# Counting edges in a graph layer: one compare marks pairs of entries, in place of sum, sum, mark and sum

**Profiler page.** One profiled execution on the slowest core, in us unless ns is written; L12 is line 12 of the kernel. 1 busy time (PEld: TensorE's weight loads), 2 busy tenths in 40 slices (PEclk: granted clock), 3 DMA queues, 4 the chain that ended last, 5 costly groups with the idle time before them and its releaser, 6 DMA issues.

```text
span 998.1 us, 7342 instructions
## 1 busy us (share of the span) xinstructions
PE 941.1 (94%) x2401; PEld 427.1 (43%) x2401; DVE 869.4 (87%) x412; ACT 833.5 (84%) x537; POOL 150.3 (15%) x94
## 2 busy tenths in 40 slices
PE   8999999997999979999899979999799997999985
PEld 5544444443444434443344434444344443444432
DVE  1599999995999959999599987999599995999945
ACT  5898988978799697996989969898789969899690
POOL 0000000061000700016000340005200070000701
PEclk9999999998999989999899999999899998999988
DMA  9997978886787857889578894888768795887200
GB/s 344 427 414 280 343 288 326 301 319 227 298 313 282 329 207 297 336 301 336 207 281 316 314 345 169 336 301 315 267 250 335 265 347 199 320 319 285 107 12 22
DMA packets 38132, 281.48 MB, mean 282 GB/s; under 512 B 2912, under 2 KB 19680, under 8 KB 21728
## 3 DMA queue, kind: packets, MB, share of 16 engines
q1 hardware_dynamic: 29200, 276.90, 73.2%
q10 hardware_dynamic: 8912, 4.33, 1.5%
HBM read 277.02 MB, written 4.19 MB: 282 GB/s over the span
## 4 chain that ended last, share of the span: by engine, by line
ACT 44%; issue 19%; DVE 15%; POOL 14%; PE 6%; ACTq 1%; DMA 0%; DVEq 0%; POOLq 0%; SPq 0%
ACT ring L351 21%; ACT ring L354 18%; DVE ring L434 7%; POOL rstd L255 4%; DVE pair_sum L448 4%; PE accT L607 3%; POOL rstd L265 3%; ACT norm_sb L240 2%; ACT norm_sb L233 2%; DVE ring L432 2%; PE turned L585 2%; POOL newton L263 2%; POOL newton L261 2%; POOL var L253 2%; PE accT L594 1%
## 5 line engine op out<-in xcount | busy, mean ns | idle before, releaser
L607 PE MATMUL accT<-ring,v_sb 128*128 128x512 f32 x2048 | 899.4, 601 | 38.8 <-ACT ring L354 38.8
L607 PEld LDWEIGHTS accT<-ring,v_sb 128*128 128x128 f32 x2048 | 393.2, 193 | 532.8 <-issue 487.2
L354 ACT ACTIVATE ring<-ring 128x4096 f32<-128x4096 f32 x128 | 461.6, 3618 | 54.5 <-DVE ring L434 51.9
L448 DVE TENSOR_TENSOR pair_sum<-ring 128x4096 bf16<-128x4096 f32 x64 | 282.8, 4419 | 79.8 <-issue 69.7
L351 ACT ACTIVATE ring<-ring 128x4096 f32<-128x4096 f32 x80 | 288.4, 3605 | 5.8 <-ACT norm_sb L240 4.6
L434 DVE SCALAR_TENSOR_TENSOR ring<-ring 128x4096 f32<-128x4096 f32 x48 | 212.1, 4419 | 17.5 <-DMA ring<-adj_tiles 17.5
L432 DVE TENSOR_SCALAR ring<-ring 128x4096 f32<-128x4096 f32 x80 | 181.7, 2288 | 8.4 <-DMA ring<-adj_tiles 8.4
L271 POOL TENSOR_TENSOR neg_mean<-row_sum,pool_const 128x8 f32<-128x8 f32 x7 | 7.9, 1133 | 695.4 <-ACT norm_sb L226 695.4
L454 DVE TENSOR_TENSOR four_sum<-pair_sum 128x2048 bf16<-128x2048 bf16 x64 | 78.4, 1225 | 2.2
L240 ACT ACTIVATE norm_sb<-y_sb,shift,rstd 128x128 f32<-128x128 f32 x56 | 22.3, 481 | 64.2 <-POOL shift L277 64.2
L466 DVE TENSOR_TENSOR marks<-marks,mark 128x2048 bf16<-128x2048 bf16 x56 | 68.6, 1225 | 1.9
(11 more groups left out here) (35 smaller groups left out, 147.3 us busy)
## 6 DMA issues: line engine op xcount, KB each, us to landing
ring<-adj_tiles SPq DMA_DIRECT2D x128, 2048.0 KB, 7.8
v_sb<-xT SPq DMA_DIRECT2D x16, 256.0 KB, 10.5
x_sb<-x SPq DMA_DIRECT2D x8, 512.0 KB, 8.4
out<-norm_sb ACTq DMA_DIRECT2D x7, 512.0 KB, 5.0
out<-norm_sb ACTq DMA_DIRECT2D x2, 256.0 KB, 2.3
wg_sb<-w_gcn ACTq DMA_DIRECT2D x1, 64.0 KB, 2.2
wp_sb<-w_proj SPq DMA_DIRECT2D x1, 64.0 KB, 2.1
ident<-identity ACTq DMA_DIRECT2D x1, 64.0 KB, 5.6
```

Of the source, the lines that this page charges most:

```text
L354: nc.scalar.activation(ring[:, t % R, :, :], ring[:, t % R, :, :], ACT.Tanh).then_inc(filtered, 1)
L448: nc.vector.tensor_tensor(pair_sum[:, :, :], tiles[:, :, 0, :], tiles[:, :, 1, :], ALU.add).then_inc(paired, 2)
L607: last = nc.tensor.matmul(accT[:, parity, a, :], v_sb[:, t, c * D:(c + 1) * D], ring[:, t % R, c, a * BANK:(a + 1) * BANK], start=(t == 0 ...
```

**Timings so far.**

| what | value |
|---|---|
| time, median of three runs (lowest, highest) | 999.64 us (998.24, 1000.22) |
| profiled execution, one of the same kernel: its span | 998.1 us |
| PE busy / DVE busy / ACT busy / POOL busy | 94% / 87% / 84% / 15% |
| mean granted TensorE clock | 0.970 |
| DVE `pair_sum`, 128x4096 bf16 from f32, x64 | 4419 ns each |
| DVE `four_sum`, 128x2048 bf16, x64 | 1225 ns each |
| DVE `mark`, 128x2048 bf16, x56 | 694 ns each |
| DVE `marks` add, 128x2048 bf16, x56 | 1225 ns each |
| ACT waits for POOL `shift` ahead of normalising, 7 times | 64.2 us in all |
| ACT waits for DVE's squaring (L434), 30 times | 51.9 us in all |
| PE matmuls of L607 wait for ACT, 7 times | 38.8 us in all |
| DVE waits ahead of `pair_sum` (written down as issue), 8 times | 69.7 us in all |

**Task.**

```python
h2       = tanh(x @ W_proj + b_proj)                 # x: 8192 x 128
sim      = tanh(adj * adj)                           # adj: 8192 x 8192, about 0.4% of it nonzero
filt     = sim * (adj > 0)
new_adj  = the 350 largest entries of each row of filt, the rest 0
feat     = relu(new_adj @ (h2 @ W_gcn) + b_gcn)
out      = layernorm(x + feat)                       # over the 128 features
```

**Modification.** For each pair of tiles, `fold_tiles` now marks pairs of entries straight from the ring. Since the entries are not negative, `-a < b` holds just where one of `a` and `b` is positive; one scalar_tensor_tensor writes that as 128 x 4096 marks. The marks of a block are added up at 4096 columns, and only at the end of a block folded to the 2048 columns that PE sums. The first pair of tiles of a block writes its marks straight into the sum. The bound of a row is compared with 350/2 in place of 350/4.

```diff
-                nc.vector.tensor_tensor(pair_sum[:, :, :], tiles[:, :, 0, :], tiles[:, :, 1, :],
-                                        ALU.add).then_inc(paired, 2)
+                nc.vector.scalar_tensor_tensor(out=target[:, :, :], in0=tiles[:, :, 0, :], scalar=-1.0,
+                                               in1=tiles[:, :, 1, :], op0=ALU.mult, op1=ALU.is_lt).then_inc(paired, 2)
+                if t == 1:
+                    return
                 dve.wait_ge(paired, 2 * (n + 1))
...
-                nc.vector.tensor_tensor(four_sum[:, :, :], pair_sum[:, :, 0:IB], pair_sum[:, :, IB:2 * IB],
-                                        ALU.add).then_inc(folded, 1)
-                dve.wait_ge(folded, n + 1)
-                if t == 1:
-                    nc.vector.tensor_scalar(block_marks, four_sum[:, :, :].rearrange("p s i -> p (s i)"), 0.0, None,
-                                            ALU.is_gt).then_inc(marked, 1)
-                    return
...
-                nc.vector.tensor_scalar(mark[:, :, :], four_sum[:, :, :], 0.0, None, ALU.is_gt).then_inc(marked, 1)
-                dve.wait_ge(marked, n + 1)
-                nc.vector.tensor_tensor(block_marks, block_marks, mark[:, :, :].rearrange("p s i -> p (s i)"),
+                nc.vector.tensor_tensor(block_marks[:, :, :], block_marks[:, :, :], pair_mark[:, :, :],
                                         ALU.add).then_inc(added_up, 1)
+                if t == NT - 1:
+                    dve.wait_ge(added_up, (b + 1) * (NT // 2 - 1))
+                    nc.vector.tensor_tensor(marks[:, parity, :], block_marks[:, 0, :], block_marks[:, 1, :],
+                                            ALU.add).then_inc(folded, 1)
...
-                pe.wait_ge(added_up, (NT // 2 - 1) * (b + 1))
+                pe.wait_ge(folded, b + 1)
```

More of the change, by code:

```diff
@@ L74, in top_k_graph_layer @@
         v_sb = sb("v_sb", [P, NT, TC * D], F32)
-        pair_sum = sb("pair_sum", [P, 2, 2 * IB], BF16)
-        four_sum = sb("four_sum", [P, 2, IB], BF16)
-        mark = sb("mark", [P, 2, IB], BF16)
+        pair_mark = sb("pair_mark", [P, 2, 2 * IB], BF16)
+        block_marks = sb("block_marks", [P, 2, 2 * IB], BF16)
         marks = sb("marks", [P, 2, 2 * IB], BF16)
@@ L140, in top_k_graph_layer @@
         folded = sem("folded")
-        marked = sem("marked")
         added_up = sem("added_up")
@@ L441, in fold_tiles @@
                 s = t % R
-                block_marks = marks[:, parity, :]
                 tiles = ring[:, s - 1:s + 1, :, :].rearrange("p s (h c) i -> p s h (c i)", h=2)
+                target = block_marks if t == 1 else pair_mark
                 dve.wait_ge(filtered, b * NT + t + 1)
-                if later or t > 1:
-                    dve.wait_ge(folded, n)
-                nc.vector.tensor_tensor(pair_sum[:, :, :], tiles[:, :, 0, :], tiles[:, :, 1, :],
-                                        ALU.add).then_inc(paired, 2)
@@ L450, in fold_tiles @@
-                dve.wait_ge(paired, 2 * (n + 1))
-                if later or t > 1:
-                    dve.wait_ge(marked, n)
-                nc.vector.tensor_tensor(four_sum[:, :, :], pair_sum[:, :, 0:IB], pair_sum[:, :, IB:2 * IB],
-                                        ALU.add).then_inc(folded, 1)
-                dve.wait_ge(folded, n + 1)
-                if t == 1:
-                    nc.vector.tensor_scalar(block_marks, four_sum[:, :, :].rearrange("p s i -> p (s i)"), 0.0, None,
-                                            ALU.is_gt).then_inc(marked, 1)
-                    return
@@ L461, in fold_tiles @@
-                if later or t > 3:
-                    dve.wait_ge(added_up, b * (NT // 2 - 1) + t // 2 - 1)
-                nc.vector.tensor_scalar(mark[:, :, :], four_sum[:, :, :], 0.0, None, ALU.is_gt).then_inc(marked, 1)
-                dve.wait_ge(marked, n + 1)
-                nc.vector.tensor_tensor(block_marks, block_marks, mark[:, :, :].rearrange("p s i -> p (s i)"),
+                if t == 1 and later:
+                    dve.wait_ge(folded, b)
+                elif t > 3:
+                    dve.wait_ge(added_up, b * (NT // 2 - 1) + t // 2 - 1)
+                elif t == 3 and later:
+                    dve.wait_ge(added_up, b * (NT // 2 - 1))
@@ L513, in _ @@
             dve.wait_ge(flag_step, 1)
-            nc.vector.tensor_scalar(above[:, :], bound[:, 0:1], TOPK / TC, None, ALU.is_gt).then_inc(flag_step, 1)
+            nc.vector.tensor_scalar(above[:, :], bound[:, 0:1], TOPK / 2, None, ALU.is_gt).then_inc(flag_step, 1)
             dve.wait_ge(rows_above, 1)
```

**After the run.** Run time went up by 2.7%.

The changed kernel takes 1026.04 us (1025.06 to 1028.46, four runs); the kernel before took 998.94 us in the same comparison (998.19 to 1000.22, four runs). The ratio is 1.027, with a 95% interval of 1.0253 to 1.0286. The profiled execution of the changed kernel took 1025.06 us, its span is 1023.3 us.

What follows compares the result with a forecast made beforehand. It took a steady block of about 119.2 us as bound by a ring of work through PE, DVE, ACT and POOL. POOL's +5.9 less about 1.1 over seven blocks gave +33 us, 1032 us; it predicted 1031 us, range 1008 to 1040.

Steps and rivals of the forecast that it cites:

- a ring: Steady block, about 119.2 us: no engine full; PE, DVE, ACT and POOL wait on each other in turn, back to tile 12.
- What DVE saves before the add of x is waited out there for PE: Between tile 12 and the add of x: DVE's saving is lost waiting for PE; only one fold, 1.0 us, lies after.
- POOL steps once for each DVE instruction: DVE's tile 8 to shift: POOL's nine instructions each end with a DVE instruction, taking 39.9 to 40.3 us, before 34.2.
- Seven blocks at +4.8 us, 33 us in all: Whole kernel: POOL's +5.9 us less about 1.1 saved gives +4.8 us for each of seven blocks, 1032 us.
- The strongest way to the other side: POOL's chain: stays at 34 us between DVE's instructions, the saved microsecond counts, ending at 992 us; faster given 0.12.

**Why the prediction was right in its cause and 5 us too high.**

The main cause of the measured outcome: behind the sums of each block, POOL (GpSimd) works out the inverse deviation and the shift in a chain of nine small instructions (a tenth, for the mean, runs earlier), and each of them ends only when a DVE instruction beside it has ended. The change makes DVE's instructions fewer and longer, so the chain takes 25.8 us where it took 20.2, and the stretch from DVE's squaring of tile 8 to the chain's last result takes 39.8 us where it took 34.2. ACT waits for that result before it goes on with tile 12, and PE waits for tile 12. With compare and add cut into halves of the same total work, that stretch took 32.5 us and the kernel 976.47 us in place of 1026.04; with ACT's normalising put two tiles later, the kernel before and the changed kernel took 942.16 and 942.68 us.

The Trainium skill ("SBUF — State Buffer", section "Who interferes with whom") states that a DVE instruction with two SBUF inputs, or one in a two-port mode, and a GpSimd instruction that reads SBUF contend for a port pair, and that the one that comes second is blocked until the first has ended. The traces agree: the same step on 128 x 8 elements took 4.26 us beside a whole compare and 2.13 us beside a half compare.

Point by point:

- *The forecast took each block as bound by a ring: PE's matmuls from tile 12 up to its transposing of the features, DVE's add of x to them, DVE's squaring of tile 8, ACT's sums, POOL, ACT's normalising, tile 12 again.* Right for the changed kernel: there DVE's add waits for PE in all seven blocks, and a block from one transposing to the next went from 119.3 to 122.9 us while DVE's busy time fell by 52.6 us. For the kernel before it was off by up to 0.5 us a block. In five of its seven blocks DVE's add came straight behind DVE's own squaring, and PE had been done 0.03 to 0.50 us earlier; so the ring went through ACT and DVE, and PE was a close second. PE's share of the chain that ended last, 6% before and 25% after, says the same.
- *What DVE saves before the add of x is waited out there for PE.* Right but for that 0.5 us: this wait grew from 1.0 to 24.7 us. From the start of the add to the end of tile 8 the forecast was 1.0 to 1.1 us saved, and it went from 15.43 to 14.42 us, 1.0 saved.
- *POOL steps once for each DVE instruction, and from tile 8 to the shift takes 39.9 to 40.3 us.* Right, and mis-sized by little: 39.8 us, so +5.6 where +5.9 was forecast.
- *Seven blocks at +4.8 us, 33 us in all.* This is the step that missed. From DVE's add to PE's start of tile 12 a block became 4.6 us longer (60.82 to 65.39), close to the forecast. But the rest of the block, from there to the next add, was put down as unchanged, and became 0.8 us shorter (58.37 to 57.53; 0.80 in the mean of six blocks). Of this, 0.6 us is PE, which worked at a granted clock of 0.50 for 3.0 us after its gap in the mean of these six blocks, where it had been 4.3 us; the other 0.2 us is the time by which DVE, and not PE, had been last before. Seven times 4.6 and six times 0.8 us less make 27.4 us; behind the seventh start of tile 12 another 0.7 us is saved, which gives 26.7. The medians differ by 27.1 us and the two traces by 25.2 us. Most of the gap between 26.7 and 25.2 is that the trace of the kernel before had lost 1.6 us near its start, which the other had not: its granted clock was 0.78 and 0.79 between 29 and 37 us, against 1.00.
- *The strongest way to the other side, that POOL finds room between DVE's instructions and the time is 992 us,* did not come about: every one of the nine instructions in the changed kernel's timeline ends within 0.1 us of the end of a DVE instruction.

**What to carry to other kernels.**

An engine's saving is worth what the ring of waits through it gives back, and a saving just ahead of a wait for another engine is worth nothing. Where a chain of small GpSimd instructions runs beside a busy DVE, count which DVE instructions end in its stretch, and not only how many microseconds of them there are: fusing DVE's work can slow the chain, and cutting a long instruction in two can speed it up, here by 50 us for 8 us more of DVE work. Better still is to give the waiting engine other work first: with two tiles in between, chains of 20.2 and 25.8 us made no difference to the time.

**What the runs showed of the hardware.**

- The `pow` step of POOL (128 x 8) outlasts the DVE instruction that it waits for. In the kernel before it took 5.70 us and ended 1.49 us behind the end of `pair_sum`; in the changed one it took 4.44 us, from the start of the wide add to the end of the clip behind it. On 128 x 4 elements beside an idle DVE it took 1.01 us, and the multiplications and additions 0.20 us each.
- PE's time at half clock after a gap is not set by the length of the gap. In the middle block it was 4.4 us after 5.6 us idle, 2.9 us after 10.0 us, 4.8 us after 8.1 us (with the add split) and 3.4 us after 2.9 us (with compare and add split); and in the one kernel with the add split, seven gaps of 7.9 to 8.1 us were followed by 3.0 to 6.2 us. In the kernel with compare and add split, which starts tile 12 at 582.84, the clock stood at full speed all through the gap and was at half only as PE worked again:

```profile
578.84:580.84 2.00, 1.10 (x3) 0.19 (x1) 0.40 (x1) 1.97 (x2) 0.00 (x0) 1.00 0.92 312
580.84:582.84 2.00, 0.00 (x0) 0.00 (x0) 0.00 (x0) 2.00 (x2) 0.00 (x0) 0.99 1.24 442
582.84:583.84 1.00, 1.00 (x1) 0.50 (x2) 0.00 (x0) 1.00 (x1) 0.00 (x0) 0.50 0.91 374
```

  What sets the length in each case was not isolated and stays open. The Trainium skill ("TensorE: Matmul & The Clock Gate", section "Part 1: The HAM clock gate") states that the window over which the gate judges PE's activity is free-running and does not reset when a kernel starts; no run here tests that.
